# Cosine attention by head pairs: values on two column halves, row sums by additions and ones, one projection per pair

### What is the reference?

```python
x = x + _L1_attn_ref(_layernorm(x, axis=-1), L1_attn_w_qkv, L1_attn_w_out, L1_attn_b_out, L1_attn_logit_scale)

def _L1_attn_ref(x, w_qkv, w_out, b_out, logit_scale):
...
    qkv = x @ w_qkv
    q, k, v = jnp.split(qkv, 3, axis=-1)
...
    qn = q / jnp.maximum(jnp.linalg.norm(q, axis=-1, keepdims=True), EPS)
    kn = k / jnp.maximum(jnp.linalg.norm(k, axis=-1, keepdims=True), EPS)
    scale = jnp.exp(jnp.minimum(logit_scale, MAX_LOG_SCALE))
    cos_dots = jnp.einsum('bhid,bhjd->bhij', qn, kn) * scale
    attn = jax.nn.softmax(cos_dots, axis=-1)
    out = jnp.einsum('bhij,bhjd->bhid', attn, v)
    out = out.transpose(0, 2, 1, 3).reshape(b, n, -1)
    return out @ w_out + b_out
```

### Which lines change?

The two heads of a pair write their values' products to the two halves of ps_out's partitions, that is through the two halves of TensorE's columns, two key tiles to a step. The column of ones goes; VectorE adds the four key tiles of the pair's exponentials (three additions of 128x1024), and a product with a 128x64 matrix of ones sums them over the partitions, once for each head, into ps_sum. VectorE takes the reciprocal of that bank (128x512) and multiplies ps_out by it on the way to outT, which holds the pair's 128 rows. One projection of 128 rows for a pair accumulates over all eight pairs in one bank, and x is added to once per batch. Keys are no longer scaled to unit length; their inverse length becomes a scale of the exponential, one for each key's partition.

```diff
-        w_out = sb("c_w_out", [VC, CHEADS, D + 1])
+
+        w_out = sb("c_w_out", [P, PAIRS, D])
+        ones = sb("c_ones", [P, CHD])
+        zeros = sb("c_zeros", [P, P], BF16)
...
-        v = sb("c_v", [P, TILES, CHEADS, VC])
-        probs = [sb(f"c_probs{i}", [P, TILES, SEQ]) for i in range(PROBS)]
-
-        w_qk_in, w_v_in = probs[0][:, :, :].rearrange("p t k -> p (t k)"), probs[1][:, 0:2, :].rearrange("p t k -> p (t k)")
-        outT = [sb(f"c_outT{i}", [VC, SEQ]) for i in range(2)]
-        rsum = sb("c_rsum", [P, 2])
+        v = sb("c_v", [P, TILES, CHEADS, CHD])
+
+        probs = [sb(f"c_probs{i}", [P, TILES, 2, SEQ]) for i in range(2)]
+
+        w_qk_in, w_v_in = probs[0][:, 0:2, :, :].rearrange("p t o k -> p (t o k)"), probs[1][:, 0, :, :].rearrange("p o k -> p (o k)")
+
+        key_scale = [sb(f"c_key_scale{i}", [P, TILES, CHEADS]) for i in range(2)]
+        tile_sums = sb("c_tile_sums", [P, 2, SEQ])
+        rsum = sb("c_rsum", [P, SEQ])
+        outT = sb("c_outT", [P, SEQ])
...
+                 *((w_out[odd * CHD:(odd + 1) * CHD, :, :],
+                    w["out"].rearrange("c (p o) d -> o c p d", o=2)[odd][0:CHD, :, 0:D]) for odd in range(2)), (b_out[:, :], w["b_out"].partition_broadcast(P)),
...
-                        done, summed = head(bb, old, s - 3), piece(after, b, s + 1)
+                        summed, p = piece(after, b, s + 1), s // 2
+                        if s % 2 == 0 and pair_of(bb, old, p - 2):
+                            normalise_pair(*pair_of(bb, old, p - 2))
                         if summed:
                             square_sum(*summed)
                         if b is not None:
-                            unit_length(b, s)
-                        if done:
-                            add_head(*done, 0)
-                            add_head(*done, 1)
-                        if done:
-                            add_head(*done, 2)
-                            add_head(*done, 3)
-                        if s % 2 == 1 and head(bb, old, s - 2):
-                            head_to_sbuf(*head(bb, old, s - 2))
+                            unit_length(b, par, s)
+                        if s % 2 == 0 and pair_of(bb, old, p - 1):
+                            add_tiles(*pair_of(bb, old, p - 1), 1)
+                        if s % 2 and pair_of(bb, old, p - 1):
+                            invert(*pair_of(bb, old, p - 1))
+                        if s % 2 and bb is not None:
+                            add_tiles(bb, p, PAIRS * bb + p, 0)
+                        if s == Y_STEP and old is not None:
+                            add_y(old)
...
-                def unit_length(b, i):
+                def unit_length(b, par, i):
+
+                    t, g = i // QK_BANKS, i % QK_BANKS
                     dve.wait_ge(inverse_ready, QK_TILES * b + i + 1)
-                    rows = raw[i % RAWS][:, :].rearrange("p (h d) -> p h d", d=CHD)
-                    nc.vector.tensor_tensor(rows, rows, inverse[i % 2][:, :].unsqueeze(2).to_broadcast([P, BANK_HEADS, CHD]),
-                                            ALU.mult).then_inc(unit_ready, 1)
-
-                def add_head(b, h, number, t):
-
-                    seen = TILES * number + t
-                    if h == 0 and t == 0:
-                        dve.wait_ge(bias_added, b + 1)
-                    dve.wait_ge(y_made, seen + 1)
-                    nc.vector.reciprocal(rsum[:, t % 2:t % 2 + 1], ps_y[:, t % 2, D:D + 1]).then_inc(rsum_ready, 1)
-                    dve.wait_ge(rsum_ready, seen + 1)
-                    x = X[:, bass.ds(TILES * b + t, 1), :].rearrange("p o d -> p (o d)")
-
-                    above_zero(dve, y_added, seen - TILES + 1)
-                    nc.vector.scalar_tensor_tensor(x, ps_y[:, t % 2, 0:D], rsum[:, t % 2:t % 2 + 1], x, ALU.mult, ALU.add)\
-                        .then_inc(y_added, 1)
-
-                def head_to_sbuf(b, h, number):
+                    if g < QK_BANKS // 2:
+                        rows = raw[i % RAWS][:, :].rearrange("p (h d) -> p h d", d=CHD)
+                        nc.vector.tensor_tensor(rows, rows, inverse[i % 2][:, :].unsqueeze(2).to_broadcast([P, BANK_HEADS, CHD]),
+                                                ALU.mult).then_inc(unit_ready, 1)
+                    else:
+                        heads = slice((g - QK_BANKS // 2) * BANK_HEADS, (g - QK_BANKS // 2 + 1) * BANK_HEADS)
+                        nc.vector.tensor_tensor(key_scale[par][:, t, heads], inverse[i % 2][:, :], unit_scale[:, heads], ALU.mult)\
+                            .then_inc(unit_ready, 1)
+
+                def add_tiles(b, p, number, half):
+
+                    tiles = probs[p % 2]
+                    if half == 0:
+                        dve.wait_ge(exp_done, 2 * (TILES * number + 2))
+                        above_zero(dve, sum_made, number)
+                        nc.vector.tensor_tensor(tile_sums[:, :, :], tiles[:, 0, :, :], tiles[:, 1, :, :], ALU.add)\
+                            .then_inc(halves_ready, 1)
+                    else:
+                        dve.wait_ge(exp_done, 2 * (TILES * number + 3))
+                        dve.wait_ge(halves_ready, 2 * number + 1)
+                        nc.vector.tensor_tensor(tile_sums[:, :, :], tile_sums[:, :, :], tiles[:, 2, :, :], ALU.add).then_inc(halves_ready, 1)
+                        dve.wait_ge(exp_done, 2 * (TILES * number + 4))
+                        dve.wait_ge(halves_ready, 2 * number + 2)
+                        nc.vector.tensor_tensor(tile_sums[:, :, :], tile_sums[:, :, :], tiles[:, 3, :, :], ALU.add).then_inc(sums_ready, 1)
+
+                def invert(b, p, number):
+                    dve.wait_ge(sum_made, number + 1)
+                    nc.vector.reciprocal(rsum[:, :], ps_sum[:, :]).then_inc(rsum_ready, 1)
+
+                def normalise_pair(b, p, number):
+                    dve.wait_ge(rsum_ready, number + 1)
                     dve.wait_ge(out_made, number + 1)
-
-                    above_zero(dve, y_made, TILES * (number - 1))
-                    nc.vector.tensor_copy(outT[h % 2][:, :], ps_out[0:VC, :]).then_inc(outT_ready, 1)
+                    above_zero(dve, projected, number)
+                    nc.vector.tensor_tensor(outT[:, :], ps_out[:, :], rsum[:, :], ALU.mult).then_inc(outT_ready, 1)
+
+                def add_y(b):
+                    dve.wait_ge(bias_added, b + 1)
+                    dve.wait_ge(projected, PAIRS * (b + 1))
+                    x = X[:, bass.ds(TILES * b, TILES), :]
+                    nc.vector.tensor_tensor(x, ps_y[:, :].rearrange("p (t d) -> p t d", t=TILES), x, ALU.add).then_inc(y_added, 1)
...
-                def exponentials(bb, s, half):
+                def exponentials(bb, par, s, half):
 
                     pair, kt = s // 2, s % 2 * 2 + half
                     act.wait_ge(scores_made, PAIR_UNITS * bb + TILES * pair + kt + 1)
+                    if kt == 0:
+
+                        above_zero(act, out_made, PAIRS * bb + pair - 1)
+                        above_zero(act, sums_ready, PAIRS * bb + pair - 1)
                     for odd in range(2):
                         h = 2 * pair + odd
-                        if kt == 0:
-
-                            above_zero(act, out_made, CHEADS * bb + h - PROBS + 1)
-                        nc.scalar.activation(probs[h % PROBS][:, kt, :], ps_scores[:, 2 * half + odd, :], ACT.Exp,
-                                             bias=shift[:, h:h + 1], scale=unit_scale[:, h:h + 1]).then_inc(exp_done, 1)
+                        nc.scalar.activation(probs[pair % 2][:, kt, odd, :], ps_scores[:, 2 * half + odd, :], ACT.Exp,
+                                             bias=shift[:, h:h + 1], scale=key_scale[par][:, kt, h:h + 1]).then_inc(exp_done, 1)
...
-                        if s % 2 == 0 and head(bb, old, s - 2):
-                            _, h, seen = head(bb, old, s - 2)
-                            act.wait_ge(out_made, seen + 1)
-
-                            above_zero(act, y_made, TILES * (seen - 1))
-                            nc.scalar.activation(outT[h % 2][:, :], ps_out[0:VC, :], ACT.Copy).then_inc(act_outT_ready, 1)
...
-                def attend(bb, h):
-                    pe.wait_ge(exp_done, 2 * (PAIR_UNITS * bb + TILES * (h // 2 + 1)))
-                    if h % BANK_HEADS == 0:
-
-                        pe.wait_ge(v_ready, V_BANKS * bb + TILES * (h // BANK_HEADS + 1))
-
-                    head_there(bb, h - 1)
-                    for kt in range(TILES):
-                        last = mm(ps_out[0:VC, :], v[:, kt, h, :], probs[h % PROBS][:, kt, :],
+                def attend(b, p, number, kt):
+
+                    pe.wait_ge(exp_done, 2 * (TILES * number + kt + 1))
+                    if kt == 0:
+                        if p % (PAIRS // 2) == 0:
+
+                            pe.wait_ge(v_ready, V_BANKS * b + TILES * (p // (PAIRS // 2) + 1))
+
```

(104 more changed lines are left out.)

### What does the profiler show before the change?

How to read it: one execution, slowest core, us unless ns; L and a number is a source line. 1 busy time by engine, 2 the same in 40 slices (tenths; PEclk the granted TensorE clock), 3 DMA queues, 4 the chain that set the end, 5 groups by cost and what they waited for, 6 DMA issues and landing times. The chain is left out here.

```text
span 4913.8 us, 75310 instructions
## 1 busy us (share of the span) xinstructions
PE 4369.9 (89%) x24904; PEld 2719.5 (55%) x24904; DVE 2793.8 (57%) x6227; ACT 2332.0 (47%) x3640; POOL 1668.3 (34%) x1340
## 2 busy tenths in 40 slices
PE   4887888868994999999999999999996888869999
PEld 2444444447992444444444444444442777759998
DVE  4555555553214444444444444444435999969998
ACT  1444444566662555555555555555552322225554
POOL 1000000036206444333433334433311455534444
PEclk8999999999995999999999999999997999989999
DMA  3111111232221000000000000000002000000000
GB/s 68 29 28 29 30 30 28 41 129 93 92 73 30 4 5 5 6 5 6 5 5 4 5 5 4 6 5 5 1 1 60 0 0 0 0 20 8 8 8 8
DMA packets 86519, 109.16 MB, mean 22 GB/s; under 512 B 14510, under 2 KB 58542, under 8 KB 85550
## 3 DMA queue, kind: packets, MB, share of 16 engines
q1 hardware_dynamic: 78016, 88.36, 7.5%
q0 software_dynamic: 8192, 16.79, 1.2%
HBM read 41.14 MB, written 37.75 MB: 16 GB/s over the span
## 5 line engine op out<-in xcount | busy, mean ns | idle before, releaser
L1750 PE MATMUL c_ps_out<-c_probs,c_v 128*65 128x512 f32 x2048 | 922.8, 593 | 0.0
L1676 ACT ACTIVATE c_probs<-c_ps_scores,c_shift,c_unit_scale 128x512 f32<-128x512 f32 x1024 | 741.2, 774 | 226.8 <-PE c_ps_scores L1738 212.4
L1634 DVE RECIPROCAL c_rsum<-c_ps_y 128x1 f32<-128x1 f32 x1024 | 171.4, 167 | 1005.4 <-PE c_ps_y L1770 994.1
L1531 POOL TENSOR_TENSOR c_square<-c_raw 128x512 f32<-128x512 f32 x256 | 277.0, 1082 | 1097.4 <-ACT c_raw L1689 1095.5
L443 DVE TENSOR_REDUCE a_neg_max<-a_ps_max 128x1 f32<-128x384 f32 (+3 forms) x704 | 429.6, 638 | 309.4 <-PE a_ps_max L571 305.4
L1738 PE MATMUL c_ps_scores<-c_queries,c_keys 64*128 64x512 f32 x2048 | 579.0, 642 | 3.1 <-issue 3.1
L1770 PEld LDWEIGHTS c_ps_y<-c_w_out,c_outT 65*128 65x128 f32 x2048 | 344.7, 190 | 369.7 <-issue 182.3
L1750 PEld LDWEIGHTS c_ps_out<-c_probs,c_v 128*65 128x65 f32 x2048 | 274.8, 138 | 450.1 <-issue 450.1
L1770 PE MATMUL c_ps_y<-c_w_out,c_outT 65*128 65x129 f32 x2048 | 424.0, 289 | 4.7 <-DVE c_outT L1646 3.0
L1538 POOL TENSOR_TENSOR c_inverse<-c_norm,c_power 128x8 f32<-128x8 f32 x256 | 423.7, 1655 | 4.3 <-DVE c_norm L1619 4.3
L504 ACT ACTIVATE a_probs<-a_ps_st 128x768 f32<-128x768 f32 x256 | 207.4, 810 | 435.8 <-PE a_ps_st L584 434.0
(11 more groups left out here) (269 smaller groups left out, 8551.0 us busy)
## 6 DMA issues: line engine op xcount, KB each, us to landing
a_heads_q<-a_parts_q SPq DMA_DIRECT2D x192, 64.0 KB
a_heads_k<-a_parts_k SPq DMA_DIRECT2D x192, 64.0 KB
b_sorted_rows<-b_nothing SPq DMA_DIRECT2D x46, 256.0 KB, 3.0
b_w_in<-b_sorted_rows SPq DMA_DIRECT2D x46, 256.0 KB, 2.8
routed_given<-b_w_in SPq DMA_DIRECT2D x46, 256.0 KB
out_dram<-x_rows SPq DMA_DIRECT2D x64, 64.0 KB, 1.5
b_w_in<-in_w_W SPq DMA_DIRECT2D x1, 2048.0 KB, 9.8
b_w<-in_w_W SPq DMA_DIRECT2D x8, 256.0 KB
```

What stands on the lines that cost most here:

```text
L1531: nc.gpsimd.tensor_tensor(square[i % 2][:, :], raw[i % RAWS][:, :], raw[i % RAWS][:, :], ALU.mult).then_inc(square_ready, 1)
L1676: nc.scalar.activation(probs[h % PROBS][:, kt, :], ps_scores[:, 2 * half + odd, :], ACT.Exp, bias=shift[:, h:h + 1], scale=unit_scale[:, h ...
L1750: last = mm(ps_out[0:VC, :], v[:, kt, h, :], probs[h % PROBS][:, kt, :], start=(kt == 0), stop=(kt == TILES - 1))
```

### How fast was the old version?

| | |
|---|---|
| median of 3 runs | 4917.09 us |
| the profiled execution's own time | 4915.88 us |
| its span | 4913.8 us, 75310 instructions |
| busy over the span: TensorE, VectorE, ScalarE, GpSimd | 89%, 57%, 47%, 34% |
| 2400 to 2800 us: TensorE, VectorE, ScalarE, GpSimd busy | 394.61, 191.07, 211.40, 158.81 us |
| TensorE's granted clock in 2400 to 2800 us | 1.00 |

### What was expected?

TensorE, 99% busy, was taken to set the pace: about 1.4 us a step saved, less 0.3 for waits, gives 1.1 x 256 = 280 us off, hence 4640 us, range 4550 to 4790.

### Faster or slower?

The kernel now needs 6.1% less time.

The changed kernel takes 4618.52 us, the median of 4 runs (4617.29 to 4619.82); the kernel before took 4917.23 us (4 runs). The ratio is 0.939, 95% interval 0.9374 to 0.9407: 299 us less.

A forecast was written before the change was run, and what follows sets the result against it.

The forecast's parts named there:

- the values on two column halves: In TensorE's attending, column halves overlap as the scores' row halves do: a step attends in 2.12 us, 1.3 less.
- The way to the other side: On TensorE, column halves do not overlap, attending keeps 3.44 us, only the projection gains: 4990 us; slower had chance 0.11.
- The projection halved: On TensorE, projection passes costing 1.66 us of a step halve; partly overlapped, so 0.65 us a step counted as saved.
- The products with ones: On TensorE, four added passes per pair cost 1.06 us, or 0.53 us a step.
- The waits given back: TensorE loses 0.3 us a step waiting on the one front bank, whose copies queue on ScalarE behind the exponentials.
- A load of 5.7 us a step: VectorE's load rises from 4.1 to about 5.7 us a step, below TensorE's 7.4, so it should hide.

### Why was the prediction right?

The forecast was 4640 us with a range of 4550 to 4790; 4618.5 us came out. It counted a step of the attention (256 of them, 8.51 us each; two steps attend one pair of heads) by TensorE's passes, as TensorE sets the pace there: 1.3 us saved on the values, 0.65 on the projection, 0.53 paid for the products with ones, 0.3 given back as waits, 1.1 us in all. The step went to 7.41 us, 1.10 less; 256 x 1.10 = 282 of the 299 us. The mechanism was right, and the sum close in part by luck, as its misses cancel (see the end of this section).

- **Main cause, the values on two column halves.** It was expected, with no row to show it, that two heads on TensorE's two column halves overlap as the scores' two row halves do (four passes in 1.06 us instead of 1.72). They overlap slightly better: four passes in 0.91 to 1.01 us, 1.97 us a step where the kernel before took 3.44. With the heads' passes put one head after the other, so that a burst stays on one half, the kernel took 4994.6 us, 376 us more than the changed kernel and 77 more than before the change. So this overlap carries all of the 299 us and pays for the ones' products besides. The way to the other side that was named (no overlap, 4990 us) is close to the time of that run, though some overlap was left there: eight passes of values and ones took 2.72 us, where 3.44 were counted.
- **The Trainium skill beside it.** "TensorE: Matmul & The Clock Gate", section "Measured speedup vs the span model", gives 2.38 times for three column tiles of 32 columns. It has no case of two halves of 64 columns in float32; here that is 1.72 / 0.985 = 1.75 times, with the mean of the four bursts of a pair. The rows agree with the Trainium skill that column tiles overlap.
- **The projection halved.** 0.65 us a step was expected. From the start of each group to the start of the next, over 2400 to 3200 us, the projection cost 1.18 us a step before and costs 0.49 now: 0.69 saved. Making the projection twice in the changed kernel cost 116 us, 0.45 us a step: such passes are paid in full. The rest, 0.69 - 0.45 = 0.24, fits that the passes stood in four small groups a step before, with some idle time between them; this part is not tested by itself.
- **The products with ones.** 1.06 us a pair was expected, 0.96 measured: 0.48 a step.
- **The waits given back.** 0.3 us a step was put down to copies out of the one front bank, which pieces, turns and values share, that queue behind the exponentials on ScalarE. The trace shows 0.51 us of it in every second step, 0.26 a step, and with the copy moved ahead of the exponentials in those steps the kernel took 4563.9 us, 55 us less; 0.3 x 256 had stood for 77. The place was right, the size a little high.
- **VectorE.** A load of 5.7 us a step was expected, from a 3.4 us reciprocal, and that it hides. It is 308.37 / 400 x 7.41 = 5.7 us, and with the reciprocal (3.357 us) replaced by an operation of 0.691 us the time stayed at 4618.0 us.
- **Keys no longer scaled.** This part was not run by itself. It takes work off VectorE, which hides, and could help TensorE only where the turn (the transposition of a piece) waited for the scaling. Before the change, in 800 us with 94 steps, TensorE stood idle before the turns for 4.4 us, 0.05 a step, by the last numbers of this row; 256 such steps make some 12 us.

```profile
L1813 PE MATMUL c_ps_front<-ident,c_raw 128*128 128x128 f32 x376 | 57.4, 274 | 4.4 <-ACT c_raw L1689 2.6 <-DVE c_raw L1625 1.4
```

The forecast lay 21 us high, some 10 of them by rounding: its terms add up to 1.12 x 256 = 287 us, and 4640 stands for 277. By the trace four terms came out better than counted: the two bursts of a step by 0.15 us (1.97 for 2.12), the ones by 0.05, the projection by 0.04, the waits on the front bank by 0.04 (0.51 in every second step, for 0.3 in each), in all 0.28 x 256 = 72 us. Against that, two costs were not in the sum. From start to start, the last product of a piece went from 0.23 to 0.33 us and the turn from 0.45 to 0.54: the first now stands ahead of a burst on column halves, and so does the turn in every second step (0.59 us there, 0.49 ahead of the projection). That is 0.19 x 256 = 49 us. The Trainium skill, "TensorEngine Tiling (Array Packing)", section "Key Properties", says that changing the tiling mode drains TensorE; these rows agree in sign, but no run took the changes of mode away. The other cost is the late first scores at every second batch: 2.5 us more idle time than before and 1.55 us more for the passes behind it, at a lower granted clock, five times, some 20 us. Why TensorE waits longer there stays open. The last 8 or so us were not traced.

### What carries over to other kernels?

Where TensorE sets the pace with outputs of 64 rows and one extra, ask whether the extra (here a column of ones) is what keeps two products from sharing the array: paying for the sums separately cost 0.48 us a step and freed 1.47 us (3.44 to 1.97). Issue the two halves in turn, one product of each head at a time; the same passes with two products of one head in a row lost everything. After such a gain look at the first bank that several steps share: its copies' place in the copying engine's queue was worth another 55 us here.

### What did the runs show of the hardware that was not expected?

VectorE and GpSimd lengthened each other (the profile's spans on GpSimd are rough). In the changed kernel the first addition of the tiles runs into GpSimd's work (start, us):

```profile
2807.61 1.04 POOL L1542 TENSOR_TENSOR c_square<-c_raw 128x512 f32<-128x512 f32 x1 [3.28 <-ACT c_raw L1722]
2807.81 1.92 DVE L1654 TENSOR_TENSOR c_tile_sums<-c_probs 128x1024 f32<-128x1024 f32 x1
...
2808.60 2.65 POOL L1549 TENSOR_TENSOR c_inverse<-c_norm,c_power 128x8 f32<-128x8 f32 x1
```

The addition of 1024 columns takes 1.92 us, where an addition of the same size a step later (L1659) takes 1.22, and GpSimd's 128x8 power operation took 2.65 us here and 2.21 in the mean; before the change it took 1.65. With the reciprocal replaced by an operation of 0.691 us the addition starts earlier and clear of GpSimd: 1.215 us, and the power 1.709 in the mean. It cost no time here, as both engines hide.
